# Rebuilding the expert stage of a two-block kernel: output bias, products of two experts, weighted activations, adds on TensorE

## The diff under test

- The output bias b2 no longer enters in the DVE product. It is carried as extra rows of `W2` into spare rows (32 to 47) of the plain projection's weights, and the transposed weights `cw` are put into the same rows of `Y1`; the projection then runs late, straight into the accumulator bank `ACC`. `XR` is gone: the sums start from `X`, and bias and accumulator enter in a last DVE operation.
- DVE multiplies two experts at once (128x512) for steps 0 to 5 and 8 to 15.
- For experts 6 and 7 of stream 0 DVE weights the activations instead (`GW`), and TensorE adds their outputs into `ACC[0]`.
- The products of steps 12 to 15 are added into `ACC[1]` by TensorE, with the identity as weights. POOL adds the other ten.
- The weights of stream 0's experts 4 to 7 now also come through DRAM, 4 and 5 as channel rows, 6 and 7 to all 128 partitions for both images. Stream 1's come in chunks of four experts. The write of stream 1's rows is issued by ACT.
- The order of the work on each engine is new.

```diff
-CW_ON_ACT = {0: 7, 1: 7, 2: 9, 3: 9}
-CHUNKS = (2, 2, 4)
-ON_POOL = 12
+PICKED = 4
+WEIGHTED = (6, 7)
+ON_PE = (12, 13, 14, 15)
...
+        W2 = sb("W2", [HID, E + PAIR, C])
...
+        rows = slice(2 * RE, 3 * RE)
+        pick = sb("pick", [CR, PICKED, PAIR, C], F32R)
...
+        cw = sb("cw", [P, STREAMS, NT, CR // RE, RE])
...
-        ACC = [bank[3], bank[7]]
-        HB = [slice(0, 2), slice(4, 6), slice(2, 4)] + [slice(0, 2), slice(4, 6)] * 2 + [slice(0, 2)]
...
+        ROWS = [bank[7], bank[5]]
+        ACC = [bank[4], bank[7]]
+        HB = [slice(b, b + 2) for b in (0, 2, 4, 0, 2, 0, 2, 5)]
...
+        Y_AT = {0: 6, 2: 5, 4: 7, 8: 0, 10: 1, 12: 2, 14: 3}
...
-            if e == 0:
-                engine.wait_ge(S["xr_ok"], j + 1)
-            else:
+            engine.wait_ge(S["t_ok"], t_done(n))
+            if e:
                 engine.wait_ge(S[f"sum{j}_ok"], e)
-            ops.tensor_tensor(SUM[:, n, :], T[:, n, :], SUM[:, n - 1, :] if e else XR[:, j, :], ALU.add).then_inc(
+            ops.tensor_tensor(SUM[:, n, :], T[:, n, :], SUM[:, n - 1, :] if e else X[:, j, :], ALU.add).then_inc(
-            sp.wait_ge(S["cwT_ok"], 2)
-            sp.dma_start(scratch[:, :, :].rearrange("i e n -> (i e) n"), cwR[:, :]).then_inc(S["rows_out"], 16)
-            sp.wait_ge(S["rows_out"], 16)
-            at = 0
-            for c, count in enumerate(CHUNKS):
+            def spread(j, e, count, ok):
                 for i in range(PAIR):
-                    sp.dma_start(CW[rows_of(i), 1, at:at + count, :].rearrange("p e n -> p (e n)"),
-                                 scratch[i, at:at + count, :].rearrange("e n -> (e n)").unsqueeze(0).broadcast_to(
-                                     [C, count * N])).then_inc(S[f"cw_spread{c}"], 16)
-                at += count
+                    sp.dma_start(CW[rows_of(i), j, e:e + count, :].rearrange("p e n -> p (e n)"),
+                                 scratch[j, i, e:e + count, :].rearrange("e n -> (e n)").unsqueeze(0).broadcast_to(
+                                     [C, count * N])).then_inc(S[ok], 16)
+            sp.wait_ge(S["row0_ok"], 1)
+            sp.dma_start(scratch[0].rearrange("i e n -> (i e) n"), Y1[rows, 0, :]).then_inc(S["rows0_out"], 16)
+            sp.wait_ge(S["rows0_out"], 16)
+            spread(0, PICKED, 2, "cw45_in")
+            sp.dma_start(CW2[:, :, :, :].rearrange("p i e n -> p i (e n)"),
+                         scratch[0, :, WEIGHTED[0]:, :].rearrange("i e n -> i (e n)").unsqueeze(0).broadcast_to(
+                             [P, PAIR, len(WEIGHTED) * N])).then_inc(S["cw67_in"], 16)
+            sp.wait_ge(S["rows1_out"], 16)
+            spread(1, 0, 4, "cw03_in")
+            spread(1, 4, 4, "cw47_in")
             for j in range(STREAMS):
-                sp.wait_ge(S[f"sum{j}_ok"], (E, ON_POOL - E + 1)[j])
-                sp.dma_start(out[j], SUM[:, E * (j + 1) - 1, :]).then_inc(S[f"out{j}_done"], 16)
+                sp.wait_ge(S["out_ok"], j + 1)
+                sp.dma_start(out[j], OUT[:, j, :]).then_inc(S[f"out{j}_done"], 16)
...
-            for n in range(ON_POOL):
-                add(pool, nc.gpsimd, n)
-            pool.wait_ge(S["t_ok"], ON_POOL + 2)
-            nc.gpsimd.tensor_tensor(SUM[:, ON_POOL, :], T[:, ON_POOL, :], T[:, ON_POOL + 1, :], ALU.add).then_inc(
-                S["pair_ok"], 1)
+            pool.wait_ge(S["w2_in"], 16)
+            nc.gpsimd.tensor_copy(pw_bd[rows, ATT, :, :], W2[rows, E:E + PAIR, :]).then_inc(S["b2_ok"], 1)
+            pool.wait_ge(S["b2_ok"], 1)
+            differences(pool, nc.gpsimd, 1)
+            for n in range(len(STEPS)):
+                if STEPS[n] not in [(0, e) for e in WEIGHTED] and n not in ON_PE:
+                    add(pool, nc.gpsimd, n)
...
+            half_tanh(0)
+            gelu(0, 1, 2, 3)
+            half_tanh(1)
+            act.wait_ge(S["cwT_mm"], 1)
+            nc.scalar.copy(Y1[rows, 0, :], ROWS[0][rows, 0:N]).then_inc(S["row0_ok"], 1)
+            gelu(4, 5)
+            weights_out(0)
+            gelu(6)
+            weights_out(1)
+            gelu(7)
+            act.wait_ge(S["row1_ok"], 1)
+            act.dma_start(scratch[1].rearrange("i e n -> (i e) n"), Y1[rows, 1, :]).then_inc(S["rows1_out"], 16)
+            gelu(8, 9, 10, 11, 12, 13, 14, 15)
...
-            def residual(j):
-                dve.wait_ge(S["pru_mm"], j + 1)
-                nc.vector.scalar_tensor_tensor(XR[:, j, :], ACC[j][:, 0:N], pb[:, :], X[:, j, :], ALU.add,
-                                               ALU.add).then_inc(S["xr_ok"], 1)
...
+            def high_and_low():
+                dve.wait_ge(S["cwT_mm"], 1)
+                nc.vector.tensor_copy(cwT[0:2 * RE, :], ROWS[0][0:2 * RE, 0:N]).then_inc(S["hi_ok"], 1)
+                dve.wait_ge(S["hi_ok"], 1)
+                nc.vector.tensor_tensor(cwT[rows, :], ROWS[0][0:RE, 0:N], cwT[0:RE, :].bitcast(F32),
+                                        ALU.subtract).then_inc(S["lo_ok"], 1)
+            def rows_out():
+                dve.wait_ge(S["cwT_mm"], 2)
+                nc.vector.tensor_copy(Y1[rows, 1, :], ROWS[1][rows, 0:N]).then_inc(S["row1_ok"], 1)
+            def routed(n):
+                j, e = STEPS[n]
+                dve.wait_ge(S["y_mm"], t_done(n))
+                if j == 0 and e < PICKED:
+                    dve.wait_ge(S["cw_act"], n // 2 + 1)
+                elif j == 0:
+                    dve.wait_ge(S["cw45_in"], 16 * PAIR)
+                else:
+                    dve.wait_ge(S["cw03_in" if e < 4 else "cw47_in"], 16 * PAIR)
+                nc.vector.tensor_tensor(T[:, n:n + 2, :].rearrange("p e n -> p (e n)"), bank[Y_AT[n]][:, :],
+                                        CW[:, j, e:e + 2, :].rearrange("p e n -> p (e n)"), ALU.mult).then_inc(S["t_ok"], 1)
+            def weighted(k):
+                n = WEIGHTED[k]
+                dve.wait_ge(S["g_ok"], n + 1)
+                dve.wait_ge(S["cw67_in"], 16)
+                nc.vector.tensor_tensor(GW[:, k, :].rearrange("p (i n) -> p i n", i=PAIR),
+                                        G[:, n, :].rearrange("p (i n) -> p i n", i=PAIR), CW2[:, :, k, :],
+                                        ALU.mult).then_inc(S["gw_ok"], 1)
+            def result(j):
+                last = (WEIGHTED[0] - 1, ON_PE[0] - 1)[j]
+                dve.wait_ge(S["acc_mm"], j + 1)
+                dve.wait_ge(S[f"sum{j}_ok"], STEPS[last][1] + 1)
+                nc.vector.scalar_tensor_tensor(OUT[:, j, :], ACC[j][:, 0:N], pb[:, :], SUM[:, last, :], ALU.add,
+                                               ALU.add).then_inc(S["out_ok"], 1)
             dve.wait_ge(S["later_ok"], 1)
             square(1)
             normalised(0)
-            normalised(1)
             largest(0)
             less_largest(0)
+            normalised(1)
+            differences(dve, nc.vector, 0)
+            beaten(dve, nc.vector, 0)
             ranks(0)
+            shares(0)
+            routing(0)
             largest(1)
             less_largest(1)
-            residual(0)
-            shares(0)
-            residual(1)
+            high_and_low()
+            shares(1)
+            beaten(dve, nc.vector, 1)
             ranks(1)
-            by_expert(0)
-            shares(1)
-            by_expert(1)
-            for n, (j, e) in enumerate(STEPS):
-                dve.wait_ge(S["y_mm"], n + 1 if n >= 12 else n // 2 * 2 + 2)
-                if j == 0:
-                    weights_out(dve, n // 2)
-                else:
-                    chunk = [c for c in range(len(CHUNKS)) if sum(CHUNKS[:c + 1]) > e][0]
-                    dve.wait_ge(S[f"cw_spread{chunk}"], 16 * PAIR)
-                nc.vector.scalar_tensor_tensor(T[:, n, :], expert_out(n), b("b2")[:, e:e + 1], CW[:, j, e, :], ALU.add,
-                                               ALU.mult).then_inc(S["t_ok"], 1)
-            dve.wait_ge(S["sum1_ok"], ON_POOL - E)
-            dve.wait_ge(S["pair_ok"], 1)
-            nc.vector.tensor_tensor(SUM[:, n - 2, :], SUM[:, ON_POOL - 1, :], SUM[:, ON_POOL, :], ALU.add).then_inc(
-                S["most_ok"], 1)
-            dve.wait_ge(S["t_ok"], n + 1)
-            nc.vector.tensor_tensor(SUM[:, n - 1, :], T[:, n - 1, :], T[:, n, :], ALU.add).then_inc(S["last_ok"], 1)
-            dve.wait_ge(S["most_ok"], 1)
-            dve.wait_ge(S["last_ok"], 1)
-            nc.vector.tensor_tensor(SUM[:, n, :], SUM[:, n - 2, :], SUM[:, n - 1, :], ALU.add).then_inc(S["sum1_ok"], 1)
+            routing(1)
+            rows_out()
+            routed(0)
+            routed(2)
+            routed(4)
+            weighted(0)
+            weighted(1)
+            routed(8)
+            routed(10)
+            result(0)
+            routed(12)
+            routed(14)
+            result(1)
...
-            def plain_rest(j):
-                nc.tensor.matmul(ACC[j][:, 0:N], bd(pw_bd[:, OTHER, :, :]), Y2[:, j, :], start=True, stop=False)
...
+            def by_expert(j):
```

(210 more changed lines are left out.)

1 line of the change is left out of this document (removed).

## The computation

```python
t = _to_tokens(x)
t = t + _L0_ffn_ref(_ln_t(t), ...)

logits = xf @ gate_w + gate_b
probs = jax.nn.softmax(logits, axis=-1)
top2_vals, top2_idx = jax.lax.top_k(probs, 2)
cw = jnp.zeros((N, Ee)).at[jnp.arange(N)[:, None], top2_idx].add(top2_vals)
def step(acc, params):
    w1, bb1, w2, bb2, we = params
    h = jax.nn.gelu(xf @ w1 + bb1, approximate=False)
    y = h @ w2 + bb2
    return (acc + we[:, None] * y, None)
```

## Baseline

| what | value |
|---|---|
| time, median of 3 runs | 51.48 us (51.43 to 52.07) |
| the profiled execution's own time | 52.02 us |
| its span | 49.9 us, 910 instructions, granted clock 1.00 |
| TensorE, matmul | 42.5 us busy, 85% of the span |
| DVE | 33.2 us, 67% |
| ACT | 30.8 us, 62% |
| POOL | 16.4 us, 33% |
| chain that ended last | PE 41%, DVE 19%, POOL 18% (all of it the adds into `SUM`), ACT 8% |

### Its profile

The page is one execution under the profiler, slowest core; times in us unless marked ns, Lnnn a source line. Parts: engine busy times, 40 slices in busy tenths (PEclk is TensorE's granted clock), DMA queues, the critical chain, the costliest instruction groups (busy, mean ns, idle before and its releaser), DMA issues.

```text
span 49.9 us, 910 instructions
## 1 busy us (share of the span) xinstructions
PE 42.5 (85%) x282; PEld 29.0 (58%) x282; DVE 33.2 (67%) x112; ACT 30.8 (62%) x72; POOL 16.4 (33%) x34
## 2 busy tenths in 40 slices
PE   3999958989989998999999997999999999990000
PEld 1997546877667565786667773574566546640000
DVE  2719835789899687926459989985922917279720
ACT  0914499894999545599296599999389073900000
POOL 4699000003703820000000000000578788879100
PEclk9999999999999999999999999999999999999999
DMA  0398830000000000000000000000003667600002
GB/s 0 79 296 204 307 150 0 0 0 0 0 0 0 0 7 13 0 7 0 0 0 0 0 0 0 0 0 0 13 0 128 210 212 179 204 26 0 0 14 91
DMA packets 1668, 2.67 MB, mean 54 GB/s; under 512 B 240, under 2 KB 1024, under 8 KB 1664
## 3 DMA queue, kind: packets, MB, share of 16 engines
q1 hardware_dynamic: 1520, 2.50, 16.1%
q10 hardware_dynamic: 144, 0.12, 0.7%
HBM read 2.34 MB, written 0.28 MB: 53 GB/s over the span
## 4 chain that ended last, share of the span: by engine, by line
PE 41%; DVE 19%; POOL 18%; ACT 8%; issue 6%; POOLq 2%; DVEq 0%
POOL SUM L235 18%; PE banks L718 5%; PE banks L805 4%; ACT PX L376 4%; PE banks L787 4%; PE banks L738 4%; PE banks L726 3%; PE banks L813 2%; DVE Q L512 2%; PE banks L834 2%; PE banks L897 2%; PE banks L839 2%; PE banks L942 2%; PE banks L829 2%; DVE XR L616 2%
## 5 line engine op out<-in xcount | busy, mean ns | idle before, releaser
L422 ACT ACTIVATE G<-banks,PB 128x512 f32<-128x512 f32 x16 | 9.8, 694 | 2.7 <-PE banks L897 2.7
L700 DVE SCALAR_TENSOR_TENSOR T<-banks,PB,CW 128x256 f32<-128x256 f32 x16 | 6.8, 474 | 4.5 <-PE banks L942 4.2
L897 PE MATMUL banks<-TN,W 64*128 64x256 f32 x64 | 8.7, 401 | 0.0
L942 PE MATMUL banks<-G,W 128*64 128x256 f32 x64 | 8.0, 387 | 0.0
L235 POOL TENSOR_TENSOR SUM<-T,SUM 128x256 f32<-128x256 f32 x10 | 7.3, 729 | 1.4
L235 POOL TENSOR_TENSOR SUM<-T,XR 128x256 f32<-128x256 f32 x2 | 1.5, 727 | 17.7 <-DVE T L700 17.7
L897 PEld LDWEIGHTS banks<-TN,W 64*128 64x128 f32 x64 | 5.6, 186 | 2.2 <-issue 0.9
L942 PEld LDWEIGHTS banks<-G,W 128*64 128x64 f32 x64 | 4.1, 136 | 2.9 <-issue 1.2
L376 ACT ACTIVATE PX<-banks,nmax 128x256 f32<-128x256 f32 x8 | 3.7, 484 | 0.8 <-DVE nmax L545 0.8
L718 PE MATMUL banks<-const-float32-0.0 128*128 128x128 f32 x14 | 3.3, 390 | 0.0
L718 PEld LDWEIGHTS banks<-const-float32-0.0 128*128 128x128 f32 x14 | 3.0, 289 | 0.5 <-issue 0.4
(11 more groups left out here) (140 smaller groups left out, 80.7 us busy)
## 6 DMA issues: line engine op xcount, KB each, us to landing
W<-in_w SPq DMA_DIRECT2D x1, 512.0 KB, 5.0
CW<-cw_rows SPq DMA_DIRECT2D x4, 128.0 KB, 3.1
CW<-cw_rows SPq DMA_DIRECT2D x2, 256.0 KB, 4.6
X<-in_x SPq DMA_DIRECT2D x2, 128.0 KB, 2.7
W<-in_w SPq DMA_DIRECT2D x1, 256.0 KB, 5.2
out_y<-SUM SPq DMA_DIRECT2D x2, 128.0 KB, 2.0
PA<-in_pack_a ACTq DMA_DIRECT2D x1, 118.5 KB, 2.8
PB<-in_pack_b SPq DMA_DIRECT2D x1, 118.0 KB, 3.4
```

Source lines behind the costliest of these rows:

```text
L422: nc.scalar.activation(G[:, n, :].rearrange("p (i t) -> p i t", i=PAIR), hidden_out(n), ACT.Gelu, bias=b("b1")[:, e:e + 1]).then_inc(S["g_ ...
L700: nc.vector.scalar_tensor_tensor(T[:, n, :], expert_out(n), b("b2")[:, e:e + 1], CW[:, j, e, :], ALU.add, ALU.mult).then_inc(S["t_ok"], 1)
L897: last = nc.tensor.matmul(hidden_out(m)[:, i, :], W1[rows_of(i), STEPS[m][1], :], TN[rows_of(i), j, :], start=True, stop=True)
L942: last = nc.tensor.matmul(expert_out(n)[rows_of(i), :], W2[:, e, :], G[:, n, i * N:(i + 1) * N], start=True, stop=True)
```

## Measured

Slower: a run takes 0.87% more time than it did.

The changed kernel takes 52.42 us (median of 17 runs, 51.83 to 53.11) against 51.78 us for the kernel before in the same rounds: a ratio of 1.0087, 95% interval 1.0056 to 1.0119. It is 0.9% slower, about 0.45 us. Ratios compare the fast runs of either kernel, while the medians are over all runs, so a ratio isn't the quotient of the medians beside it. In the traces the last DVE operation ends at 48.03 us instead of 47.66 us.

The account below looks back on a forecast made before the run. POOL's chain of adds was taken as the bound, then the transfers: weights at 43.1 us, products 44.6, adds 45.2, last DVE operation 45.8, store 48.0 instead of 49.9, so 51.48 - 1.9 = 49.6 us; range 48.3 to 51.1.

Parts of the forecast that it names:

- The last DVE operation was forecast to end at 45.8 us: End of the expert stage: the last DVE operation follows the identity adds and ends at 45.8 us, the store at 48.0.
- POOL's chain of adds bound the kernel before, and ten adds instead of thirteen would free it: Expert stage: POOL's adds, about 0.87 us start to start, run without a gap from 35.45 us; three fewer are left.
- the 44.2 forecast: POOL's end in the expert stage: about 35.5 + 10 x 0.87 = 44.2 us, so POOL no longer ends last.
- Products of two experts cost 0.68 us: DVE in the expert stage: a pair of products costs about 0.68 us instead of 2 x 0.474 us.
- Stream 1's rows leave half a microsecond earlier: Early DVE work: shorter by two residuals, so stream 1's rows leave about half a microsecond earlier.
- The write takes 1.4 us as before, so the reads start at 36.2 us and the weights land at 43.1: Stream 1's weights: 1 MB read from about 36.2 us, with 1.4 us to start, lands at about 43.1 us.
- the 6.9 forecast: Stream 1's weight reads: 5.5 us for 1 MB at 191 GB/s, and 1.4 us to start.
- 0.75 MB of new reads ahead: Stream 0's reads, 4 us on the same queues: delaying stream 1's write and read by 2 us gives about 51.5 us.
- Two double products end at 44.6, the identity adds at 45.2: End of the expert stage: after weights at 43.1 us, two double products end at 44.6, the identity adds at 45.2.
- What bounds the stage: Expert stage: POOL's adds before the change, stream 1's weight broadcast close behind; after it the transfers end last.
- such a wait: TensorE, holding all second products behind stream 1's transposes: any further wait makes the kernel slower than about 51.5 us.

## Looking back

### Why the prediction was wrong

The forecast was 49.6 us, 1.9 us faster; measured were 52.42 us against 51.78, 0.9% slower. The main cause: the gain on DVE and POOL was real, but the change put two new things on the path, 2.0 us of identity adds on a TensorE that was already full, and a hold-up of stream 1's weights by a new 512 KB read for stream 0. With both left out (the 512 KB read and the four adds) the kernel took 50.16 us, a ratio of 0.9658 to the kernel before; times 51.48 that is 49.7 us. That this meets the forecast 49.6 doesn't bear out its sum, which counted the read and 0.6 us of adds in. With the read alone left out the ratio was 0.9892, with the adds alone 0.9972, against 1.0087 with both in.

The traces of the two kernels give the same account. Counted from the normalisation of stream 0, the last product ends at the same moment (22.36 us before, 22.42 after), so nothing was won ahead of it, and what follows it takes 1.97 us instead of 1.56. The last DVE operation was forecast to end at 45.8 us and ended at 48.03: about 1.5 us of that miss lie ahead of the end of the last product (46.06 us instead of 44.6), about 0.8 behind it.

- **POOL's chain of adds bound the kernel before, and ten adds instead of thirteen would free it.** Half right. POOL held the chain that ended last, but by little: in the kernel before, the closing DVE sums waited only 0.26 us for its last add, after products that ended at 46.10 us, so a shorter chain of adds alone could win little more than that. The forecast set no bound on this. After the change POOL left the chain, and stream 1's adds kept their pace of about 0.87 us; two of stream 0's took 1.06 and 0.99 us instead of 0.73, while DVE weighted the activations, which POOL's later wait covered. But it ended at 46.92 us, not at the 44.2 forecast, because its first add of stream 1 waited 2.41 us for a product that waited for its weights. A count of operations times their cost gives an end only if they never starve.
- **Products of two experts cost 0.68 us.** Right: 0.688 us, as a 128x512 copy out of a bank does.
- **Stream 1's rows leave half a microsecond earlier.** Right, and a little more: 34.14 us instead of 34.95, and 0.7 us counted from the normalisation of stream 0.
- **The write takes 1.4 us as before, so the reads start at 36.2 us and the weights land at 43.1.** This step failed. The write took 3.8 us, the reads started at 37.97 us and the last completed at 44.68 us. The reads themselves took 6.7 us, close to the 6.9 forecast; the lateness came from the write. The forecast named 0.75 MB of new reads ahead as a danger, and priced it at 2 us, which gave 51.5 us, but kept it out of the likeliest case and even out of its range, which ended at 51.1. With the 512 KB read left out, the same write took 1.5 us. It was issued by another engine than the reads, and was held up all the same. The Trainium skill, in DMA: Bandwidth & Descriptors, section "Issuing engines are not separate DMA queues", says that DMAs of all engines run on the same 16 DMA engines and interleave; this trace agrees: the write issued by ACT behind reads issued by SP took 3.8 us, against 1.4 for the same 16 KB with nothing ahead.
- **Two double products end at 44.6, the identity adds at 45.2.** This step failed most. It set 0.6 us for two adds at the end, though the change has four. One add of 128x256 takes 0.50 us of TensorE on average (1.99 us for four), and all four stand behind the last expert output in TensorE's order, so 2.0 us stand between that output and the last DVE operation even when the products come early: with the 512 KB read left out, the adds started right behind the last output, at 45.15 us, and the last operation at 47.18. Before, three DVE sums did that work: the last product ended at 46.10 us and the last sum at 47.66, 1.56 us later; after, the last product ends at 46.06 us and the last operation at 48.03, 1.97 us later.
- **What bounds the stage.** The forecast weighed POOL and the transfers and gave TensorE's work no term, though the page showed it busy in every slice of the stage. Its last expert output ended at 44.97 us before and at 44.71 after, without a gap from 33.25 us on in the changed kernel. The 0.72 us for which TensorE waited just before, for stream 1's weights out of DVE, stand on the same path: all expert outputs now lie behind that transpose in its order. The forecast named such a wait as a danger and gave it no price. The full TensorE is why, with the weights on time again, only about 1.0 us came back and not the 2.3 us that the write had lost: the products then waited for TensorE. The fp32 matmuls are costly: one expert's output for both images, two matmuls of 256 columns on half the array's columns each, passes every 0.43 us (two experts from 41.95 to 42.81 us) at a granted clock of 1.00, that is 2.4 GHz. The Trainium skill, in FP8 and Floating Point Precision, section "TensorE Precision Notes", says that true fp32 takes four passes through the array; an estimate from it, 4 x 256 columns at 2.4 GHz with the two matmuls side by side, is 0.427 us, and the trace agrees with 0.43.
- **TensorE alone?** No. With the read, the adds and also stream 1's plain projection left out, TensorE was done 1.02 us earlier than with that projection in, but the kernel took 50.31 us, the same within the interval: POOL's last add, late by its weights, released the end 1.16 us after the last product.

That the order of the two streams' transfers can be changed so that the write isn't held up, with all bytes still moved, was not tried; nor were the identity adds at another place in TensorE's order, or expert outputs ahead of stream 1's transpose.

### What to carry to other kernels

When work is taken off the engine that ends last, list for every engine and for the transfers when the last piece of the stage would be ready, and count the work that the receiving engine has to do after its own last piece: an engine that shows no gap in the stage can't take an addition for nothing, even a small one at the end. A large read put in front of a small write that starts a dependent read can hold that write up: here 512 KB cost a 16 KB write 2.3 us, though another engine had issued it, while 256 KB ahead of it cost nothing that the trace shows. And when several paths end together, an experiment on one of them shows little; take them away together, and read who releases the last operation.

### What the runs showed of the hardware that was not expected

DVE and POOL slowed each other where DVE multiplied two tensors in SBUF. The timeline of the changed kernel, one DVE product at a time and POOL's adds beside them:

```profile
37.88 0.69 DVE L714 TENSOR_TENSOR GW<-G,CW 128x512 f32<-128x512 f32 x1 [0.75 <-DMA CW<-cw_rows]
...
38.49 1.22 DVE L714 TENSOR_TENSOR GW<-G,CW 128x512 f32<-128x512 f32 x1
```

```profile
37.23 0.72 POOL L231 TENSOR_TENSOR SUM<-T,SUM 128x256 f32<-128x256 f32 x1
...
38.10 1.06 POOL L231 TENSOR_TENSOR SUM<-T,SUM 128x256 f32<-128x256 f32 x1
...
39.30 0.99 POOL L231 TENSOR_TENSOR SUM<-T,SUM 128x256 f32<-128x256 f32 x1
```

The same DVE product takes 0.69 and then 1.22 us, and the two POOL adds that overlap them 1.06 and 0.99 us instead of 0.73. The products out of a bank (L707, 0.68 to 0.69 us each, all seven) and the adds beside those show none of it. The Trainium skill, in SBUF — State Buffer, section "Who interferes with whom", says that a DVE instruction with two SBUF inputs contends with a GpSimd instruction that reads SBUF; this trace agrees, with these numbers. Here it cost about 0.6 us on POOL ahead of a wait of 2.41 us, so nothing at the end.
